# Keys weighted as the stationary operand, and masked score windows in 64-row tiles, in a two-batch recurrent attention and feed-forward kernel

## The chip, the cores and the metric

One Trainium2 chip, all 8 cores. Each core computes 2 of the 16 batch rows by itself; the cores exchange nothing. The metric is the device time of the slowest core in microseconds, the median of several executions. A core has TensorE (PE, with PEld for its weight loads), VectorE (DVE), ScalarE (ACT), GpSimdE (POOL) and SyncE (SP), which work in parallel, each through its own instructions in order, and wait for each other by semaphores.

## The reference

```python
xn = layernorm(x)                                  # (16, 2048, 1024)
# attention, per batch row and per head (16 heads of 64, segments of 64 rows, 32 segments)
scores = q @ k.T / 8, causal
att_t = softmax(scores where the key's segment is the query's or the one before it)
out_t = att_t @ v
att = softmax(scores)                              # all causal keys
awc = att * exp(index_decays)                      # one factor per row within a segment
pcs = awc.sum(rows of a segment)                   # (32 segments, 2048 keys)
w[r] = sum over earlier segments r' < r of mega**(r-1-r') * pcs[r']
w = w / (w.sum over the segment's rows' keys + 1e-5)
kv[r] = sum over keys s of w[r, s] * outer(k[s], v[s])       # (32, 64, 64)
out_lin[r] = q[r] @ kv[r]
y = sigmoid(mix) * out_t + (1 - sigmoid(mix)) * out_lin
s = y @ Wc.T
g = silu(down(silu(gate(xn)) * up(xn)))   # int weights / 127
out = x + s * g
```

## The kernel before

A core does its two batch rows one after the other. A row has three stages: layernorm and the projections q, k, v (to DRAM), a main stage, and an output stage (`y @ Wc.T`, times g, plus x), which for the first row overlaps with the next row's layernorm. The main stage takes most of the time, and the change is there.

The main stage is one loop over `i` of 17 steps with 32 half-steps `hs` each, written out for each engine in the same order. Step `i` does the scores of head `i`, the second half of the work of head `i - 1` (all that needs the softmax's sums), and a share of the feed-forward part. Each half-step ends on PE with four feed-forward matmuls of 512 columns (gate and up, L1654) or, in 32 of every 128 half-steps, six (down projection, L1675). These 32 run from half-step 24 of i = 3, 7, 11 and 15 to half-step 23 of the step after it.

Scores of a head come in units, one in most half-steps, given by the table `UNITS`. A unit goes into one of three PSUM slots: PE writes it, DVE takes the row maximum, ACT the exponential with its row sum (each exponential with an accumulator is followed by a short read of it), and then the slot is free for the next unit of that slot, some three half-steps on. Kinds of units:

- "H", a piece: 128 queries against up to 1024 earlier keys (`pe_piece`, L1510, with a small mask matmul L1515; DVE L1177; ACT L895).
- "W", a window: the keys of the own and the preceding segment for several chunks of 128 queries. Before: four windows a head (half-steps 0, 7, 15, 21), each four chunks of 192 keys, which PE computes as four matmuls of 64 rows (L1493) and four mask matmuls of the full array (L1497); DVE takes four maxima in one reduce (L1167), ACT four exponentials of 192 columns (L884) into `Ew`.
- "T", a transpose: POOL scales `Ew` by the softmax's sums into `Ews` (L423), PE transposes it (L1558 and L1561), ACT copies it (L912) into `EwT`. Four a head (half-steps 25, 29 and, for the head before, 5 and 11).

The second half for head `i - 1`: pcs (PE L1540, weights `Call`, at half-steps 31, 0, 2, 3), its copy (ACT L922), one matmul to w (L1574, half-step 5), its copy `w2` (ACT L927, half-step 6). Then the kv sums in 24 bands, one for 128 keys and one half of the segments (`jp`): DVE multiplies `w2` by v (L1272) into one of eight buffers `vwb`, PE contracts over the 128 keys with k as stationary 128x64 operand (L1590 for segments in the lower 64 output partitions, L1593 for the upper). DVE makes them at half-steps 7 to 14 (jp = 1) and 17 to 20 (jp = 0), PE uses them at 9 to 16 and 23, 24. At half-steps 20 and 28 `pe_y` adds q times kv (L1616) and the windows' share (L1625, L1627); ACT copies y (L942) and stores it.

Other names: ACT L962 is the tanh of a gate, which DVE L1287 (the gate's product) needs and PE waits for at its next use of `ps_x`; L935 copies kv; ACT L903 is the small exponential `f`.

## Time and profile before

| | |
|---|---|
| median of 3 executions | 2637.62 us (2637.1 to 2793.78) |
| profiled execution, its slowest core (3) | span 2640.7 us (the others 2622.1 to 2636.0) |
| busy: PE, DVE, ACT, POOL | 2345.1, 1635.2, 1338.6, 340.0 us |
| matmuls, DVE and ACT instructions | 17760, 2919, 3235 |
| granted clock of PE, mean of the core | 0.963 |

The span is counted from the first to the last instruction of the core. Busy times are unions, so of matmuls that run beside or into each other each moment counts once; a matmul's own duration (379 ns for 512 columns) is longer than the distance to the next.

### The profile page before, as it was taken

To read this page: it belongs to the slowest core of one execution; us is meant where nothing else is said; L and a number is where in the kernel's file an instruction comes from. 1 tells how busy PE (TensorE), PEld (TensorE's weight loads), DVE (VectorE), ACT (ScalarE), POOL (GpSimd) and SP (SyncE) were. 2 spreads that over 40 slices of the span, in tenths; PEclk is the share of its full clock that TensorE was granted. 3 is DMA by queue.
4 is the path that set the end of the run, shared out by engine and by line. 5 is a ranking of instruction groups with operands and counts; after the bars stand their busy time and mean duration, and the time that the engine had idled before them with its cause. 6 is when DMAs were issued, how large, how long until landed. Compare 5 with 4: busy or idle time off the path is not lost.

```text
span 2640.7 us, 53722 instructions; the slowest of 8 cores (2622.1 to 2640.7 us)
## 1 busy us (share of the span) xinstructions
PE 2345.1 (89%) x17760; PEld 1005.4 (38%) x17760; DVE 1635.2 (62%) x2919; ACT 1338.6 (51%) x3235; POOL 340.0 (13%) x279
## 2 busy tenths in 40 slices
PE   4897799899999999997869979999999999999977
PEld 2443333333334333333335433433333333433333
DVE  5333687477767767883434227776786788577622
ACT  2235566366656656663113346665665566566510
POOL 0000121110010111001230001011001101110115
PEclk9997899899999999998989979999999999999988
DMA  8896986653345435425695463444434433344158
GB/s 211 196 255 152 218 212 160 148 147 119 104 127 154 131 111 162 117 69 146 232 320 202 160 161 113 135 121 149 128 102 139 133 117 102 120 154 126 64 177 271
DMA packets 174124, 407.05 MB, mean 154 GB/s; under 512 B 50976, under 2 KB 81952, under 8 KB 172192
## 3 DMA queue, kind: packets, MB, share of 16 engines
q1 hardware_dynamic: 141744, 330.19, 41.9%
q0 software_dynamic: 14384, 37.76, 8.1%
q10 hardware_dynamic: 17728, 35.66, 4.3%
q8 instruction: 152, 2.49, 0.4%
q14 instruction: 116, 0.95, 0.1%
HBM read 323.85 MB, written 109.05 MB: 164 GB/s over the span
## 4 chain that ended last, share of the span: by engine, by line
PE 52%; DVE 18%; issue 11%; DMA 11%; ACT 6%; ACTq 1%; DVEq 1%; SPq 0%; POOL 0%; POOLq 0%
PE ps_xy L1654 13%; PE ps_xy L1675 12%; DVE nm L1177 6%; DVE pool L1272 6%; PE ps_s L1398 4%; PE ps_s L1413 3%; DMA pool<-scr_wd 3%; PE ps_pm L1540 2%; PE ps_xy L1398 2%; PE ps_s L1510 2%; ACT pool L884 2%; DMA kD<-pool 2%; PE ps_s L1497 2%; PE ps_pm L1590 2%; DVE nm L1167 1%
## 5 line engine op out<-in xcount | busy, mean ns | idle before, releaser
L1654 PE MATMUL ps_xy<-pool 128*128 128x512 bf16 x3072 | 794.2, 382 | 33.5 <-DVE pool L1287 21.8
L895 ACT ACTIVATE pool<-ps_s,nm 128x1024 bf16<-128x1024 f32 (+4 forms) x480 | 478.4, 997 | 417.7 <-DVE nm L1177 413.3
L1177 DVE TENSOR_REDUCE nm<-ps_s 128x1 f32<-128x1024 f32 (+4 forms) x480 | 510.0, 1063 | 159.8 <-PE ps_s L1515 142.5
L1675 PE MATMUL ps_xy<-pool 128*128 128x512 bf16 x1536 | 381.0, 388 | 56.0 <-DMA pool<-scr_wd 30.7
L1272 DVE TENSOR_TENSOR pool<-pool 128x1024 bf16<-128x1024 bf16 (+8 forms) x768 | 365.6, 518 | 26.5 <-PE ps_pm L1593 21.9
L1654 PEld LDWEIGHTS ps_xy<-pool 128*128 128x128 bf16 x3072 | 247.1, 98 | 348.6 <-issue 145.7
L423 POOL TENSOR_TENSOR pool<-pool,rt 128x768 bf16<-128x768 bf16 x128 | 191.0, 1508 | 1289.5 <-DVE rt L1228 1289.2
L884 ACT ACTIVATE pool<-ps_s,nm 128x192 bf16<-128x192 f32 x512 | 208.6, 419 | 196.9 <-DVE nm L1167 193.9
L1287 DVE SCALAR_TENSOR_TENSOR pool<-pool,ps_xy 128x512 f32<-128x512 f32 x192 | 132.0, 687 | 171.1 <-ACT pool L962 163.4
L1510 PE MATMUL ps_s<-pool 64*128 64x512 bf16 (+3 forms) x928 | 190.1, 373 | 40.8 <-ACT pool L884 33.7
L1675 PEld LDWEIGHTS ps_xy<-pool 128*128 128x128 bf16 x1536 | 135.2, 99 | 234.5 <-issue 105.7
L1593 PE MATMUL ps_pm<-pool 128*64 128x512 bf16 (+4 forms) x768 | 215.5, 359 | 0.0
L1398 PE MATMUL ps_s<-pool 128*128 128x512 bf16 x688 | 159.3, 388 | 23.1 <-DVE pool L1090 14.1
L1167 DVE TENSOR_REDUCE nm<-ps_s 128x4 f32<-128x768 f32 x128 | 119.8, 936 | 88.6 <-PE ps_s L1497 88.3
L895 ACT ACTIVATE pool<-ps_pm,nm 128x128 bf16<-128x128 f32 (+3 forms) x224 | 116.5, 520 | 83.3 <-DVE nm L1177 82.0
L1590 PE MATMUL ps_pm<-pool 128*64 128x512 bf16 (+4 forms) x512 | 139.9, 337 | 19.3 <-DVE pool L1272 9.9
L1297 DVE TENSOR_TENSOR pool<-pool,ps_xy 128x512 bf16<-128x512 f32 x192 | 131.9, 687 | 27.1 <-PE ps_xy L1654 9.2
L1305 DVE SCALAR_TENSOR_TENSOR pool<-pool,ps_xy 128x512 bf16<-128x512 f32 x64 | 44.0, 687 | 167.4 <-ACT pool L969 167.3
L1510 PEld LDWEIGHTS ps_s<-pool 64*128 64x128 bf16 x928 | 47.6, 93 | 245.1 <-issue 245.1
L912 ACT ACTIVATE pool<-ps_pm 128x768 bf16<-128x768 bf16 x128 | 103.2, 806 | 67.9 <-PE ps_pm L1561 67.9
L962 ACT ACTIVATE pool<-ps_xy 128x512 f32<-128x512 f32 x192 | 114.8, 598 | 2.1 <-PE ps_xy L1654 2.1
L1177 DVE TENSOR_REDUCE nm<-ps_pm 128x1 f32<-128x128 f32 (+3 forms) x224 | 106.1, 474 | 5.0 <-PE ps_pm L1515 5.0
(125 smaller groups left out, 2707.5 us busy)
## 6 DMA issues: line engine op xcount, KB each, us to landing
pool<-scr_gu SPq DMA_DIRECT2D x168, 512.0 KB, 3.7
pool<-scr_wd SPq DMA_DIRECT2D x56, 768.0 KB, 8.8
pool<-x SPq DMA_DIRECT2D x44, 512.0 KB, 8.8
...
```

The costliest lines, as they stand in the source:

```text
L423: g.tensor_tensor(out=self.Ews[q % 2].rearrange("p (c m) -> p c m", c=4)[:, :, 64:256], in0=self.Ew[:, 1024 * q:1024 * q + 1024].rearrange ...
L884: inst = a.activation(out=self.Ew[:, 256 * j + 64:256 * j + 256], in_=self.ring[sl][:, o:o + 192], func=AF.Exp, bias=self.nm[hp][:, 32 + j ...
L895: a.activation(out=self.E[:, e0:e0 + w], in_=self.ring[sl][:, 0:w], func=AF.Exp, bias=self.nm[hp][:, j:j + 1], accum_out=self.acc[hp][:, j ...
L1167: ch.did(v.tensor_reduce(out=self.nm[n % 2][:, 32 + 4 * q:36 + 4 * q].rearrange("p (k j) -> p k j", k=2), in_=ps, axis=AXX, op=ALU.max, ne ...
L1177: ch.did(v.tensor_reduce(out=self.nm[n % 2][:, j:j + 1], in_=self.ring[sl][:, 0:w], axis=AXX, op=ALU.max, negate=True), s["mx"], NPC * n + ...
L1272: ch.did(v.tensor_tensor(out=self.vwb[n % NVB][:, (lo - 16 * jp) * 64:1024] .rearrange("p (r e t) -> p r e t", e=32, t=2), in0=w.unsqueeze ...
L1398: mm = t.matmul(ps[:, 512 * k:512 * k + 512], self.wqk_sb[p][:, D * j + 128 * dc:D * j + 128 * dc + 128], self.xn[:, c0:c0 + 512], start=d ...
L1510: mm = t.matmul(ps[:, 512 * k:512 * k + e], qd[rb:rb + 64, 128 * c:128 * c + 128], kd[rb:rb + 64, m0 + 512 * k:m0 + 512 * k + e], start=Tr ...
L1590: mm = t.matmul(self.ps_m[0:64, 64 * (lo - b0):512], kt, self.vwb[n % NVB][:, 64 * (lo - b0):512], start=M == 0, stop=M == 8 * jp + 3)
L1593: mm = t.matmul(self.ps_m[64:128, 64 * (l1 - b0 - 8):512], kt, self.vwb[n % NVB][:, 64 * (l1 - b0):1024], start=M == 0, stop=M == 8 * jp + ...
L1654: mm = t.matmul(ps, self.wgu[U % NWG][:, 1024 * part + 128 * dc:1024 * part + 128 * dc + 128], self.xb[:, 512 * dc:512 * dc + 512], start= ...
L1675: mm = t.matmul(ps, self.h[:, 512 * hc + 128 * tc:512 * hc + 128 * tc + 128], self.wd[:, 512 * hc:512 * hc + 512], start=hc == 0, stop=hc ...
```

## The change

The kv sums swap their operands. DVE now multiplies `w2` by k, two segments to a 128-wide block (`kwb`); each block is the stationary 128x128 operand of one matmul against the 64 columns of v. A band starts at segment 2m in place of 2m + 1, so that it holds whole pairs of segments. kv of an even segment thus stands in the lower 64 partitions and of the odd one next to it in the upper, so y, its store, the output rows (two 64-row blocks a tile, with their x, g and out transfers in halves) and `pe_y` are permuted alike. There are 136 such matmuls a head for 24 bands.

The windows come as two units (half-steps 0 and 15) of eight chunks with 128 keys each: for the upper 64 queries both segments of the chunk, for the lower 64 queries the chunk's first segment and, in the free 64 columns, the segment before. Every matmul is then one of a 64x64 tile, and so are the masks (one triangle `tri_sb`, four matmuls of four blocks of 64 columns). Transposes go in two units of eight 128x128 (half-steps 5 and 25), POOL scales in two, and `pcs` has 16 more matmuls a head as the two halves of a chunk have columns of their own. A copy of v shifted by one chunk in its upper 64 partitions, `vsh`, is loaded for the even segments. `hu_sb` and small DVE tiles move into the pool; `hu_sb` is loaded at the main stage's start and PE waits for it. The clearing of `Ew` and `Ews` falls away.

```diff
-         (5, 2, "T", 2, 0), (6, 0, "H", 14, 1), (7, 1, "W", 1, 0), (8, 2, "H", 2, 0), (9, 0, "H", 13, 0),
+         (5, 2, "T", 1, 0), (6, 0, "H", 14, 1), (8, 2, "H", 2, 0), (9, 0, "H", 13, 0), (10, 1, "H", 13, 1),
...
-        out.append((pos, 3, c % 4, c // 4, 1, c))
+        out.append((pos, "even", c % 4, c // 4, 0, c))
+        out.append((pos, "odd", c % 4, c // 4, 0, c))
...
-        out.append((1, m, max(16, 2 * m + 1), 7 + m // 2, 9 + m // 2))
+        out.append((1, m, max(16, 2 * m), 7 + m // 2, 9 + m // 2))
...
+        sy.dma_start(out=self.hu_sb, in_=self.c_hu).then_inc(s["hu"], 16)
         self.sp_block(sy, b, 0)
...
+            sy.dma_start(out=self.vsh[p % 2][0:64, :], in_=self.vD[b, p][0:64, :]).then_inc(s["lk%d" % (p % 2)], 16)
+            sy.dma_start(out=self.vsh[p % 2][64:128, 128:L],
+                         in_=self.vD[b, p][64:128, 0:L - 128]).then_inc(s["lk%d" % (p % 2)], 16)
...
+                if i == 16 and c == 14:
+                    sy.wait_ge(s["y"], 2 * H * (b + 1))
...
+                    for u in range(2, 4):
+                        self.sp_gf(sy, b, u)
...
-        for kk in range(4):
-            j = 4 * q + kk
-            o = self.wtile(kk)
-            inst = a.activation(out=self.Ew[:, 256 * j + 64:256 * j + 256], in_=self.ring[sl][:, o:o + 192],
+        for kk in range(8):
+            j = 8 * g + kk
+            inst = a.activation(out=self.Ew[:, 128 * j:128 * j + 128], in_=self.ring[sl][:, 128 * kk:128 * kk + 128],
...
+        for kk in (0, 4, 1, 5, 2, 6, 3, 7):
+            c = PERM[8 * g + kk]
+            o, c0, rb = 128 * kk, 128 * c, 64 * (kk // 4)
+            q, k = self.qd[n % 2][rb:rb + 64, :], self.kd[n % 2][rb:rb + 64, :]
+            t.matmul(ps[64:128, o:o + 128], q[:, c0 + 64:c0 + 128], k[:, c0:c0 + 128], start=kk % 4 == 0, stop=False,
+                     tile_position=(rb, 64))
+            t.matmul(ps[0:64, o:o + 64], q[:, c0:c0 + 64], k[:, c0:c0 + 64], start=kk % 4 == 0, stop=False,
+                     tile_position=(rb, 0))
...
+        for half in range(2):
+            for bank in range(2):
...
+                mm = t.matmul(dst[cb:cb + 64, :, cb:cb + 64], self.id_sb[rb:rb + 64, rb:rb + 64], tri, start=False,
+                              stop=True, tile_position=(rb, cb))
...
-            kt = self.kt[p % 2][:, 128 * M + vo:128 * M + vo + 64]
...
+            v = self.v[p % 2][:, 128 * M + vo:128 * M + vo + 64]
+            for j in range(lo // 2, 8 * jp + 8):
+                j0 = j - 8 * jp
+                mm = t.matmul(self.ps_m[:, 64 * j0:64 * j0 + 64], self.kwb[n % NKB][:, 128 * j0:128 * j0 + 128], v,
+                              start=M == 0 and j0 == 0, stop=M == 8 * jp + 7)
```

PE at half-steps 10 and 11, before (a piece, two bands, the feed-forward matmuls; a T unit, two bands):

```order
1309 L1510 MATMUL ps_s<-pool 128x512
1310 L1510 MATMUL ps_s<-pool 128x128
1311 L1515 MATMUL ps_s<-hm_sb,hu_sb 128x64
1312 L1590 MATMUL ps_pm<-pool 64x512
1313 L1593 MATMUL ps_pm<-pool 64x512
1314 L1590 MATMUL ps_pm<-pool 64x512
1315 L1593 MATMUL ps_pm<-pool 64x512
1316 L1654 MATMUL ps_xy<-pool 128x512 x4
1317 L1558 MATMUL ps_pm<-id_sb,pool 128x64 x4
1318 L1561 MATMUL ps_pm<-id_sb,pool 128x128 x4
```

The same place now:

```order
1032 L1526 MATMUL ps_s<-pool 128x512
1033 L1526 MATMUL ps_s<-pool 128x128
1034 L1531 MATMUL ps_s<-hm_sb,pool 128x64
1035 L1605 MATMUL ps_pm<-pool 128x64 x16
1036 L1662 MATMUL ps_xy<-pool 128x512 x4
1037 L1605 MATMUL ps_pm<-pool 128x64 x16
1038 L1662 MATMUL ps_xy<-pool 128x512 x4
```

The pairs of 64-row outputs became sixteen matmuls with all 128 output rows, the shape of the feed-forward ones behind them, and the T unit of half-step 11 is gone.

ACT from half-step 14 to 19, before (a piece, the window, `f`, a piece, the copy of kv, a piece, the tanh, a piece):

```order
391 L895 ACTIVATE pool,acc<-ps_s,nm 128x384
392 L884 ACTIVATE pool,acc<-ps_s,nm 128x192 x4
393 L903 ACTIVATE f<-diff 128x24
394 L895 ACTIVATE pool,acc<-ps_s,nm 128x1024
395 L935 ACTIVATE pool<-ps_pm 128x512
396 L895 ACTIVATE pool,acc<-ps_pm,nm 128x384
397 L962 ACTIVATE pool<-ps_xy 128x512
```

The same place now:

```order
190 L908 ACTIVATE pool,acc<-ps_s,nm 128x384
191 L897 ACTIVATE pool,acc<-ps_s,nm 128x128 x8
192 L916 ACTIVATE pool<-pool 128x24
193 L908 ACTIVATE pool,acc<-ps_s,nm 128x1024
194 L947 ACTIVATE pool<-ps_pm 128x512
195 L908 ACTIVATE pool,acc<-ps_pm,nm 128x384
196 L974 ACTIVATE pool<-ps_xy 128x512
```

Eight exponentials of 128 columns stand where four of 192 stood, ahead of the same rows.

ACT from half-step 20 to 23, before (a piece, the copy of y, the window, the tanh, two stores, two pieces):

```order
400 L895 ACTIVATE pool,acc<-ps_pm,nm 128x512
401 L942 ACTIVATE pool<-ps_pm 128x512
402 L884 ACTIVATE pool,acc<-ps_s,nm 128x192 x4
403 L962 ACTIVATE pool<-ps_xy 128x512
404 L950 DMA yD<-pool 64x512 x2
405 L895 ACTIVATE pool,acc<-ps_s,nm 128x1024
```

The same place now:

```order
199 L908 ACTIVATE pool,acc<-ps_pm,nm 128x512
200 L954 ACTIVATE pool<-ps_pm 128x512
201 L974 ACTIVATE pool<-ps_xy 128x512
202 L962 DMA yD<-pool 64x512 x2
203 L908 ACTIVATE pool,acc<-ps_s,nm 128x1024
```

The window ahead of the tanh is gone.

## Rows read from the trace of the kernel before

**Rows 1.** The page, busy us (share of the span) and instructions:

```profile
PE 2345.1 (89%) x17760; PEld 1005.4 (38%) x17760; DVE 1635.2 (62%) x2919; ACT 1338.6 (51%) x3235; POOL 340.0 (13%) x279
```

**Rows 2.** Stretches, start:end and length, busy us of each engine, PEclk, DMA share:

```profile
867.52:883.21 15.69, 14.82 (x87) 5.33 (x87) 15.26 (x26) 9.45 (x25) 0.00 (x0) 1.00 0.20 68
883.21:901.94 18.73, 16.86 (x123) 6.82 (x123) 16.59 (x36) 12.87 (x39) 3.07 (x2) 1.00 0.28 91
901.94:924.66 22.72, 22.04 (x253) 10.24 (x253) 13.87 (x25) 14.78 (x35) 2.89 (x2) 1.00 0.56 147
2277.80:2295.66 17.86, 17.71 (x102) 6.48 (x101) 14.39 (x26) 9.91 (x26) 1.08 (x2) 1.00 0.43 159
2295.66:2316.70 21.04, 20.58 (x141) 8.38 (x140) 13.91 (x27) 11.91 (x36) 4.24 (x4) 1.00 0.09 22
```

**Rows 3.** The chain of waits, half-step 28 to 5: start us, us, what:

```profile
906.73 0.39 PE ps_pm L1616 x16
...
909.10 1.73 PE ps_xy L1654 x8
...
919.28 1.09 DVE nm L1177
...
921.56 0.50 ACT pool L922
```

**Rows 4.** Timeline of PE: start us, us, instructions in a row:

```profile
700.43 1.04 PE L1654 MATMUL ps_xy<-pool 128*128 128x512 bf16 x4
...
701.40 0.33 PE L1510 MATMUL ps_pm<-pool 64*128 64x384 bf16 x1
...
901.94 0.27 PE L1558 MATMUL ps_pm<-id_sb,pool 64*128 64x64 bf16 x4
902.15 0.40 PE L1561 MATMUL ps_pm<-id_sb,pool 128*128 128x128 bf16 x4
902.38 1.03 PE L1654 MATMUL ps_xy<-pool 128*128 128x512 bf16 x4
```

**Rows 5.** Groups by shape: count, busy us, mean ns, idle before:

```profile
L1177 DVE TENSOR_REDUCE nm<-ps_s 128x1 f32<-128x1024 f32 x256 | 311.6, 1217 | 71.9 <-PE ps_s L1515 54.6 <-PE ps_s L1510 16.8
...
L1272 DVE TENSOR_TENSOR pool<-pool 128x1024 bf16<-128x1024 bf16 x288 | 185.4, 681 | 4.6 <-ACT pool L927 4.6
...
L1167 DVE TENSOR_REDUCE nm<-ps_s 128x4 f32<-128x768 f32 x128 | 119.8, 936 | 88.6 <-PE ps_s L1497 88.3 <-issue 0.3
...
L1561 PEld LDWEIGHTS ps_pm<-id_sb,pool 128*128 128x128 bf16 x512 | 29.7, 99 | 6.8
L1272 DVE TENSOR_TENSOR pool<-pool 128x576 bf16<-128x576 bf16 x64 | 28.8, 450 | 0.0
...
L895 ACT ACTIVATE pool<-ps_pm,nm 128x128 bf16<-128x128 f32 x64 | 23.4, 366 | 2.3 <-DVE nm L1177 1.2
```

**Rows 6.** Timeline of ACT and PE after the window of half-step 15:

```profile
885.73 0.42 ACT L884 ACTIVATE pool<-ps_s,nm 128x192 bf16<-128x192 f32 x1 [1.46 <-DVE nm L1167]
...
888.11 0.39 PE L1510 MATMUL ps_s<-pool 64*128 64x512 bf16 x2
```

**Rows 7.** Timeline of PE, half-steps 21 and 24, idle before in brackets:

```profile
893.11 0.34 PE L1493 MATMUL ps_s<-pool 64*128 64x192 bf16 x4
...
893.73 1.03 PE L1654 MATMUL ps_xy<-pool 128*128 128x512 bf16 x4
...
899.60 0.37 PE L1510 MATMUL ps_s<-pool 64*128 64x512 bf16 x2 [0.40 <-ACT pool L884]
...
900.95 1.02 PE L1654 MATMUL ps_xy<-pool 128*128 128x512 bf16 x4 [0.42 <-DVE pool L1287]
```

**Rows 8.** Half-steps 7 to 14 of step 4, first batch row, columns as in Rows 2:

```profile
486.47:521.41 34.94, 23.05 (x102) 7.37 (x101) 14.56 (x26) 10.12 (x26) 2.77 (x4) 0.76 0.89 188
```

**Rows 9.** DMA issues: count, KB each, median us from issue to landing:

```profile
hu_sb<-c_hu SPq DMA_DIRECT2D x1, 32.0 KB, 8.8
```

More of the change, by code:

```diff
@@ L259, in _alloc_sbuf @@
         self.E = carve(E_LEN + 384, BF16)
-        self.Ew = carve(16 * 256, BF16)
-        self.Ews = [carve(1024, BF16) for _ in range(2)]
-        assert self.at <= 85 * 1024
-        self.EwT = carve(6 * 768, BF16)
+        self.Ew = carve(16 * 128, BF16)
+        self.Ews = carve(1024, BF16)
+        self.vsh = [carve(L, BF16) for _ in range(2)]
+        self.EwT = carve(3 * 1024, BF16)
         self.pcs_sb = carve(512, BF16)
         self.w2 = carve(1024, BF16)
-        self.vwb = [carve(1024, BF16) for _ in range(NVB)]
+        self.kwb = [carve(1024, BF16) for _ in range(NKB)]
         self.kv_sb = [carve(512, BF16) for _ in range(2)]
         self.y_st = [carve(512, BF16) for _ in range(2)]
+        self.nmin = carve(8, F32)
+        self.diff = [carve(24, F32) for i in range(2)]
+        self.f = [carve(24, F32) for i in range(2)]
+        self.facc = carve(24, F32)
+        self.fr = carve(24, F32)
+        self.rr = carve(16, F32)
+        self.hu_sb = carve(128, BF16)
         assert self.at <= x_at
@@ L347, in pool_program @@
             g.wait_ge(s["lntr"], NCH * (b + 1))
-            for par in range(2):
-                g.memset(self.Ews[par], 0.0)
-            g.memset(self.Ew, 0.0).then_inc(s["su_p"], 1)
-            g.wait_ge(s["su_p"], 3 + b)
             self.barrier(g, 2 * b)
@@ L642, in sp_main @@
                 if i == 16 and c == 7:
-                    sy.wait_ge(s["ewt"], 4 * H * (b + 1))
+                    sy.wait_ge(s["ewt"], 2 * H * (b + 1))
                     for j in range(2):
                         sy.wait_ge(s["go%d" % j], 16 * (16 * b + 12))
-                    for u in range(4):
+                    for u in range(2):
                         self.sp_gf(sy, b, u)
@@ L651, in sp_main @@
                         self.sp_yf(sy, b, k)
+                if i == 16 and c == 14:
+                    sy.wait_ge(s["y"], 2 * H * (b + 1))
+                    for j in range(2):
+                        sy.wait_ge(s["go%d" % j], 16 * 16 * (b + 1))
+                    for u in range(2, 4):
+                        self.sp_gf(sy, b, u)
     def sp_cast(self, sy, kind, u, part):
@@ L931, in act_second @@
                 k = 2 * m + (1 if jp == 1 else 2)
-                a.wait_ge(s["kv"], NVW * m + end)
+                a.wait_ge(s["kv"], NKW * m + end)
                 if m > 0:
@@ L1120, in dve_main @@
         s = self.sem
-        v.wait_ge(s["su_p"], 3 + b)
+        if b == 0:
+            v.wait_ge(s["su_p"], 2)
         for i in range(17):
@@ L1528, in pe_pcs @@
             o *= 128
-            if part < 2:
+            if part in (0, 1):
                 e0 = E_OFF[PERM[pos]] + 128 * kb
@@ L1554, in pe_ewt @@
         else:
[L1555 to L1561 removed]
+            t.wait_ge(s["ex"], NPC * (n + 1))
+        for kk in range(8):
+            mm = t.matmul(self.ps_pb[:, 128 * kk:128 * kk + 128], self.Ews[:, 128 * kk:128 * kk + 128],
                           self.id_sb, start=True, stop=True, is_transpose=True)
@@ L1689, in _consts @@
     c_hu = np.where(first & (i[None, :] < 64), 1.0, 0.0)
-    off = j[None, :] - 64
-    ok = (off <= i[:, None]) & ~(up & (j[None, :] < 64))
-    c_wm = np.where(ok, 0.0, NEG)
-    c_wm0 = np.where(ok & (j[None, :] >= 64), 0.0, NEG)
+    c_tri = np.where(j[None, :] > i[:, None] % 64, NEG, 0.0)
+    c_neg = np.full((128, SEG), NEG)
     same = i[:, None] // 32 == i[None, :] // 32
```

310 lines of the change are left out of this document (141 added, 169 removed), and 8 rows, old and new, of the table UNITS.

## The prediction

> **What bounds the kernel now.** I read the page first [rows 1]: TensorE busy 89%, VectorE 62%, ScalarE 51%. That looks like a TensorE bound, and an average hides the places where it isn't one. So I cut one head (57.14 us; from half-step 24 of i = 3, 7, 11, 15 on, 32 half-steps have the down projection with six matmuls each, all others gate and up with four) at half-steps 7, 15, 25 and 7 again, in the table by stretch [rows 2]. Its first three rows are those stretches of a gate/up head. Half-steps 7 to 14 take 15.69 us with VectorE busy 15.26: VectorE sets the pace there. Half-steps 15 to 24 take 18.73 us, VectorE 16.59, TensorE 16.86: they wait for each other. Only half-steps 25 to 38 (22.72 us, VectorE 13.87) are TensorE's. With the down projection the same 18 half-steps take 17.86 and 21.04 us with VectorE at 14.39 and 13.91: TensorE's. The chain of waits says the same [rows 3]: in half-steps 3 to 5 it runs over a maximum and the copy L922, not over matmuls.
>
> So a saving on TensorE is worth its size in six heads, and much less in 24; there I follow the order of the engines.
>
> **TensorE, part by part.** A run of four feed-forward matmuls before a unit of another tile shape takes 0.97 us (700.43 to 701.40) where eight in a row take 1.73, or 0.87 for four [rows 3, 4]: a change of tile shape costs about 0.10 us.
> Windows: 0.62 us (893.11 to 893.73) and 0.10 to enter, four times 0.72 = 2.9 us [rows 4, 7]. New: 24 matmuls in 64x64 tiles and 4 masks of 256 columns, twice. L1616 alone issues 64x64 tiles now, on two diagonal quadrants, 16 in 0.39 us with the shape change, so 0.018 each [rows 3, 4]; that gives 0.43 for 24, and without any overlap it is 16 x 0.029 + 8 x 0.056 = 0.91. The masks are 0.11 (four quadrants at once; 0.216 us for 512 columns) to 0.43. The tile changes add 0.20. Bounds are 0.74 to 1.54 for a window; I take 0.75, nearest to L1616. Saving 2.9 - 1.5 = 1.4 us a head, at worst -0.2.
> Transposes (T): 0.44 us and 0.10, four times, 2.2 us [rows 4]. New: two of 8 x 0.056 (four L1561 in 0.23) without a change of shape: 0.9. Saving 1.3.
> kv sums: the 24 bands are now pairs of matmuls that run beside each other in two column halves: 16 full pairs at 0.216 (1.73 / 8) and eight shorter ones worth four, 4.3 us, and ten half-steps with one more change of shape, 1.0. New: 136 matmuls of 128x128 weights and 64 columns. No row has that. Below: L1558 (64 rows, 128 columns of weights, 64 moving) has 0.029, 0.21 us for four with the change after them. Above: L1561 (128x128 weights, 128 moving) has 0.056. I take 0.029, as both have 128-column weights and 0.056 is just what 128 columns take to stream: 3.9 us. Saving 1.4; at 0.056 a loss of 2.3.
> pcs: 16 more matmuls of 64 columns, 0 to 0.029 each, 0.4 taken, as they stand behind the 128-column one in the same column group. y: 0.1 saved. vsh is two half-height loads more per two heads, on DMA engines that are 20 to 56% busy [rows 2]: hidden, as it is asked for together with v, a head ahead of its use. Uncovered it holds back the first product of a head, by what its landing is late.
> Sum: 1.4 + 1.3 + 1.4 - 0.4 + 0.1 = 3.8 us less a head; with window and kv sums at their worst ends 1.5 us more than before.
>
> **VectorE and ScalarE.** VectorE loses 4 x 0.94 and gains 2 x 1.22 (the 1024-wide maximum), -1.3 us; of the 24 products, 15 get 64 columns more, (681 - 450) / 448 x 64 = 0.033 us each, +0.5, half of it in half-steps 7 to 14 [rows 5]. ScalarE: one window now is 4 exponentials of 0.42 us, 0.4 apart, 1.6 us [rows 6]. A 128-column one takes 366 ns [rows 5], so 0.35 apart, 2.8 us for eight. **A window becomes 1.2 us longer on ScalarE and 0.28 on VectorE**, and everything queued behind it (the exponential of the next piece, the tanh, the next one) is 1.5 us later.
>
> **Where that lands in a gate/up head.** I carry the shift of each engine (new minus before) forward from half-step 15.
> Half-steps 15 to 20: the maximum ends 0.28 later. ScalarE's first exponential began at 885.73 and the fourth ended 1.6 later; TensorE took the slot again at 888.11 [rows 6]. New they end at 885.73 + 0.28 + 2.8 = 888.8, so half-step 18 begins 0.8 late, although TensorE is there earlier. The pieces of half-steps 16 and 17 are 1.2 late on ScalarE, and half-step 20 begins 0.9 late.
> Half-step 21: its window and matmuls are gone (0.72), and with that half-step 22 is back at about 0. VectorE's queue still puts half-step 23 at +0.6.
> Half-steps 23 and 24: here before loses most. The maximum of the window of 21 (0.94) stands ahead of the piece's, its exponentials hold the slot (TensorE idles to 899.60) and the tanh behind them, and that one the feed-forward matmuls till 900.95 [rows 7]: 0.40 + 0.42 of idle that the rows name, and 0.36 + 0.3 of the sequencer's ahead of them. All of that (1.5) and 0.2 of kv work go: half-step 25 begins at +0.6 - 1.7 = -1.1.
> Half-step 27 waited for a T copy behind ScalarE's late queue, -0.5; half-step 29 loses its T, 0.5, partly eaten by the copy of y: -1.9 at half-step 31.
> Half-steps 0 to 6: the window of eight takes back. The chain runs window, next piece, tanh, the maximum at 919.28, the copy L922 at 921.56, a matmul, L927 and the first product; the two with times are in [rows 3]. All of these move by 0.28 + 1.2 - 0.36 (ScalarE stood idle that long ahead of the next piece) + 0.1 (pcs) - 1.9 = -0.7, L927 by -0.5, as the T copy ahead of it is 0.2 wider. Between L927 and the product VectorE had the maximum of the window at 7 (0.94); without it the product begins at -1.0.
> Half-steps 7 to 14: VectorE's own pace, +0.27.
> Sum: **57.14 becomes 56.4, 0.75 us gained of 3.8.** The rest becomes idle time of TensorE.
>
> **The sum.** 24 heads x 0.75 = 18. Six down-projection heads x 3.8 = 23: their half-steps are 0.43 longer, so the queue of a window fits into the three that it has. If it doesn't, they gain as the others do, 4.5 in all. The first and last steps of i, without windows or without kv sums, 4 for both batches. Off that: in the first batch, head 4 spends 34.94 us on half-steps 7 to 14 where its like takes 17.86, under DMA at 89% [rows 2, 8]; what was gained before is swallowed, 4.5. hu_sb is now loaded behind the barrier, and TensorE waits for it before the first window: at its old place it landed after 8.8 us behind other loads [rows 9], 0 to 8.8 here, 2.5 taken because the queue is empty after the barrier, twice, 5. Out rows in 64-row halves: twice the DMAs to issue on SyncE and ScalarE, and two g loads asked for only after the last y, behind the y loads on SyncE's queue; 0 to 4, 2 taken. Together 45 - 11.5 = 33.5 us. The profiled execution's span (2640.7) is 3.1 us over the median of 2637.6, so the shares hold for it: **2604 us**, 1.3% faster. 2% is about what a measurement of this kernel tells from no change.
>
> **The rivals.**
> *More comes through.* My ledger puts the window's 1.5 us in the chain twice. If queues give way (the maxima of other pieces go ahead, y's copy hides) and a gate/up head gives half of the 3.8 us, it is 24 x 1.9 + 27 - 11.5 = 61: 2577. For it: VectorE is idle 2.1 of 18.73 us in half-steps 15 to 24 [rows 2]. Against: the chain of [rows 3].
> *No recovery at half-step 21.* If half-steps 22 to 24 wait for VectorE anyway, the gain of 1.7 there is lost and a gate/up head costs 0.9 more than now: 24 x 0.9 - 27 + 11.5 = +6, 2644. It decides if the waits at 899.60 and 900.95 stay [rows 7].
> *Slower: the weights set the pace of the kv sums.* At 0.056 us a matmul, 136 cost 3.7 more. Half-steps 9 to 16 have 100 of them, beside eight times 0.97 of feed-forward and about 1.8 of pieces: 12.5 us of TensorE at 0.029, 15.2 at 0.056, against VectorE's 15.26 - 0.94 + 0.27 = 14.6, so +0.6; half-steps 23 and 24 pay 1.0; the down-projection heads and the two ends all of it: 24 x 1.6 + 8 x 3.7 = 68, less 33.5: 2672. It turns a gain to a loss from 0.042 us on.
> *Weight loads don't overlap at all.* A 128x128 load is recorded with 99 ns [rows 5]. One for each kv matmul, back to back, adds 136 x (0.099 - 0.029) = 9.4 us a head, 7.3 where TensorE idles 14.6 - 12.5 in half-steps 9 to 16: 24 x 7.3 + 8 x 9.4 - 33.5 = +217, 2855. Against it: four L1561 with their loads take 0.23 us [rows 4]. The Trainium skill (TensorE: Matmul & The Clock Gate, "LDWEIGHTS (loading the stationary operand)") gives a load as its columns over 1.2 GHz, 107 ns here, an estimate that would make 136 of them 14.5 us a head if nothing hid them. By that rule, the trace agrees on the length of one load and not on the pace of several.
>
> **How the numbers follow.** Forecast 0.55 (its own range 2580 to 2628), more comes through 0.22, no recovery 0.09, weight pace 0.10, no overlap 0.04. Under 2585 us lie 0.08 of the forecast and 0.16 of the second case: faster 0.24. Over 2690: 0.07. Within 2%: 0.69. The range 2558 to 2670 takes in the first three cases nearly whole and the nearer half of the fourth.
>
> **What would show it.** In the changed profile: kv matmuls (ps_pm, 128*128, 64 columns) about 0.03 us apart; window units near 0.75 us; TensorE's busy time down by some 100 us but the span by a third of that; a new wait of TensorE for the window's exponentials at half-step 18, none at 24; L922 still awaited; the head at 56.4 us, 15.5, 17.6 and 23.2 in the stretches of [rows 2], and the down-projection ones shorter by 1.9 and 1.6 us. I am wrong if the windows' queue is cheaper than drawn (then half-step 18 doesn't wait), or if a kv matmul takes over 0.04 us.

## The result, and the profile after

The changed kernel takes **2668.9 us** (median of 4 runs, 2662.0 to 2706.4) against 2637.4 for the kernel before on the same chip: ratio **1.0113** (95% interval 1.0094 to 1.0132), 1.1% slower. The forecast was 2604, 1.3% faster. A run far above the median, as the 2706 here, had one die at a lower clock; ratios leave such runs out.

The page of the profiled execution, slowest core (answers to [rows 1]):

```profile
span 2669.9 us, 60644 instructions; the slowest of 8 cores (2639.3 to 2669.9 us)
PE 2243.9 (84%) x21600; PEld 1043.9 (39%) x21600; DVE 1631.6 (61%) x2855; ACT 1263.9 (47%) x3171; POOL 260.4 (10%) x209
```

TensorE is busy 101 us less, near the 100 of the forecast, and the span is 29 us longer. VectorE is busy almost as long as before, though the forecast took 1.3 - 0.5 = 0.8 us a head (26 us) from it.

The same stretches as in [rows 2], half-steps 7, 15, 25 and 7 again of the same gate/up head (core 7), and below them the two of the down-projection head; columns are start:end, length, busy us of each engine, granted clock, DMA:

```profile
871.74:887.29 15.55, 13.23 (x137) 6.11 (x135) 14.51 (x25) 7.29 (x15) 0.00 (x0) 1.00 0.22 69
887.29:909.00 21.71, 17.53 (x165) 7.75 (x165) 18.11 (x35) 13.04 (x41) 1.90 (x1) 0.84 0.25 74
909.00:931.67 22.67, 21.44 (x281) 10.22 (x280) 13.17 (x24) 14.58 (x42) 1.93 (x1) 1.00 0.54 153
...
2293.21:2310.02 16.81, 15.94 (x153) 7.51 (x151) 13.77 (x25) 8.04 (x17) 1.08 (x2) 1.00 0.49 173
2310.02:2331.12 21.10, 18.60 (x184) 8.29 (x183) 13.86 (x27) 11.73 (x36) 3.01 (x3) 1.00 0.09 23
```

The first stretch is as forecast (15.5), the third better than forecast (23.2). Half-steps 15 to 24 are the loss: 21.71 us where 17.6 were forecast and 18.73 stood before; their mean granted clock is 0.84. In the down-projection head the first stretch is 1.05 us shorter than before where 1.9 were forecast, and the second is no shorter (21.10 against 21.04) where 1.6 were forecast. What happens in them, on VectorE, GpSimd and TensorE (timelines: start, us, instructions in a row, idle time before):

```profile
897.56 0.22 DVE L1241 TENSOR_SCALAR rt<-pool,tw_col 128x8 f32<-128x8 f32 x1
897.68 2.41 DVE L1284 TENSOR_TENSOR pool<-pool 128x512 bf16<-128x512 bf16 x2
900.19 0.69 DVE L1309 TENSOR_TENSOR pool<-pool,ps_xy 128x512 bf16<-128x512 f32 x1
```

```profile
897.98 1.90 POOL L420 TENSOR_TENSOR pool<-pool,rt 128x1024 bf16<-128x1024 bf16 x1 [36.79 <-DVE rt L1241]
```

```profile
898.84 0.39 PE L1526 MATMUL ps_s<-pool 64*128 64x512 bf16 x2
901.03 1.02 PE L1662 MATMUL ps_xy<-pool 128*128 128x512 bf16 x4 [1.80 <-DVE pool L1309]
...
904.54 1.90 PE L1662 MATMUL ps_xy<-pool 128*128 128x512 bf16 x4
906.37 0.60 PE L1526 MATMUL ps_s<-pool 64*128 64x512 bf16 x2
...
907.44 1.73 PE L1662 MATMUL ps_xy<-pool 128*128 128x512 bf16 x4
```

VectorE makes rt, and rt releases GpSimd's scaling of the window's weights (L420), now one instruction of 1024 columns. VectorE's next two kv products, 512 and 384 columns, should take 0.68 us together and take 2.41: the second starts with the scaling and ends 0.2 us after it. Behind it stands the h product L1309, and behind that, after 1.80 us idle, the feed-forward matmuls of half-step 22. Then the same four matmuls that took 1.02 us take 1.90 and 1.73: the granted clock has gone from 1.00 to 0.50, that is from 2.4 to 1.2 GHz.

```profile
898.84:902.60 3.76, 1.41 (x8) 0.44 (x8) 3.66 (x9) 0.93 (x3) 1.04 (x1) 0.93 0.00 0
902.60:904.50 1.90, 1.73 (x28) 1.44 (x29) 1.60 (x3) 1.12 (x3) 0.00 (x0) 0.50 0.15 33
904.50:906.37 1.87, 1.87 (x9) 0.49 (x7) 0.12 (x1) 1.36 (x4) 0.00 (x0) 0.50 0.20 45
```

The two parts of this loss aren't equally regular. In another head of the same core (half-steps 15 to 24 of i = 2, second batch) TensorE waits just as long for h, and the clock stays:

```profile
1699.89:1718.86 18.97, 14.79 (x166) 6.56 (x166) 17.67 (x35) 12.18 (x40) 1.89 (x1) 1.00 0.22 67
```

```profile
1713.50 1.02 PE L1662 MATMUL ps_xy<-pool 128*128 128x512 bf16 x4 [1.80 <-DVE pool L1309]
```

The groups by shape show that the held product is in every head (64 are two a head, one of them beside the scaling):

```profile
L1284 DVE TENSOR_TENSOR pool<-pool 128x384 bf16<-128x384 bf16 x64 | 72.4, 1131 | 0.0
L420 POOL TENSOR_TENSOR pool<-pool,rt 128x1024 bf16<-128x1024 bf16 x64 | 122.1, 1908 | 1443.0 <-DVE rt L1241 1443.0
L1605 PE MATMUL ps_pm<-pool 128*128 128x64 bf16 x4352 | 208.0, 198 | 45.6 <-DVE pool L1284 32.5 <-ACT pool L954 6.1 <-issue 1.7
```

The last row settles the unknown on which two rivals hung: 4352 kv matmuls with 208.0 us of busy time, and 28 to 29 ns from one start to the next in a row of them. The weights didn't set a slower pace.

There is one more new wait in half-steps 15 to 24, at half-step 18, for the eight exponentials; the forecast had this half-step begin 0.8 us late:

```profile
890.63 1.04 PE L1662 MATMUL ps_xy<-pool 128*128 128x512 bf16 x4
893.33 0.39 PE L1526 MATMUL ps_s<-pool 64*128 64x512 bf16 x2 [1.67 <-ACT pool L897]
```

And two outside the heads: into the output stage, and into each main stage.

```profile
2579.85 0.44 PE L1635 MATMUL ps_pm<-pool 128*64 128x64 bf16 x16
2589.16 1.44 PE L1376 MATMUL ps_s<-pool 128*128 128x512 bf16 x3 [8.86 <-SPq L301]
```

```profile
1568.84 0.28 PE L1501 MATMUL ps_s<-pool 64*64 64x128 bf16 x1 [6.28 <-DMA pool<-c_hu]
```

**Where 29 us came from**, each part from the start of the same matmuls in both traces (core 3 before, core 7 after): up to half-step 25 of the first step -1; from there to half-step 7 of i = 1, and from half-step 7 to 24 of i = 16, in both batches, -7; the 30 full heads between +17; from the end of the first batch's to half-step 25 of the second's first step +8; the last batch's end +12.

### The profile page after: what moved, and what is told of

It is laid out like the page before. It is cut to its first block, busy times and chain, and to the rows that moved or that the text cites. A ratio compares the mean times of both kernels' runs of the same rounds, so it can differ in the third digit from the quotient of the medians.

```text
span 2669.9 us, 60644 instructions; the slowest of 8 cores (2639.3 to 2669.9 us)
## 1 busy us (share of the span) xinstructions
PE 2243.9 (84%) x21600; PEld 1043.9 (39%) x21600; DVE 1631.6 (61%) x2855; ACT 1263.9 (47%) x3171; POOL 260.4 (10%) x209
## 4 chain that ended last, share of the span: by engine, by line
PE 49%; DVE 19%; issue 12%; DMA 11%; ACT 6%; SPq 1%; DVEq 1%; ACTq 1%; POOL 0%; POOLq 0%
PE ps_xy L1662 13%; PE ps_xy L1683 9%; DVE pool L1284 9%; DVE nm L1190 7%; PE ps_s L1410 5%; PE ps_pm L1605 3%; PE ps_pm L1559 3%; DMA pool<-scr_wd 3%; PE ps_s L1425 3%; PE ps_s L1526 2%; PE ps_xy L1410 2%; ACT pool L897 2%; PE ps_s L1376 1%; PE ps_xy L1425 1%; DMA kD<-pool 1%
## 5 line engine op out<-in xcount | busy, mean ns | idle before, releaser
L1284 DVE TENSOR_TENSOR pool<-pool 128x1024 bf16<-128x1024 bf16 (+7 forms) x768 | 422.6, 594 | 38.1 <-PE ps_pm L1605 20.1
L1683 PE MATMUL ps_xy<-pool 128*128 128x512 bf16 x1536 | 375.2, 386 | 50.3 <-DMA pool<-scr_wd 33.5
L1662 PEld LDWEIGHTS ps_xy<-pool 128*128 128x128 bf16 x3072 | 256.5, 99 | 348.5 <-issue 141.9
L420 POOL TENSOR_TENSOR pool<-pool,rt 128x1024 bf16<-128x1024 bf16 x64 | 122.1, 1908 | 1443.0 <-DVE rt L1241 1443.0
L897 ACT ACTIVATE pool<-ps_s,nm 128x128 bf16<-128x128 f32 x512 | 179.7, 376 | 172.9 <-DVE nm L1179 172.9
L1605 PE MATMUL ps_pm<-pool 128*128 128x64 bf16 x4352 | 208.0, 198 | 45.6 <-DVE pool L1284 32.5
L1605 PEld LDWEIGHTS ps_pm<-pool 128*128 128x128 bf16 x4352 | 165.8, 101 | 132.1 <-issue 120.3
L1683 PEld LDWEIGHTS ps_xy<-pool 128*128 128x128 bf16 x1536 | 136.3, 99 | 206.3 <-issue 73.8
L1410 PE MATMUL ps_s<-pool 128*128 128x512 bf16 x688 | 160.8, 391 | 19.9 <-DVE pool L1102 12.7
L1309 DVE TENSOR_TENSOR pool<-pool,ps_xy 128x512 bf16<-128x512 f32 x192 | 132.1, 688 | 69.8 <-PE ps_xy L1662 55.6
L1179 DVE TENSOR_REDUCE nm<-ps_s 128x8 f32<-128x1024 f32 x64 | 76.3, 1192 | 79.3 <-PE ps_s L1513 79.3
L1376 PE MATMUL ps_s<-pool 128*128 128x512 bf16 x352 | 90.4, 420 | 37.3 <-DMA pool<-yD 19.8
L1559 PE MATMUL ps_pm<-pool,Call 128*32 128x256 bf16 (+2 forms) x3936 | 104.1, 236 | 13.4 <-issue 12.4
```

What stands on the lines that cost most here:

```text
L897: inst = a.activation(out=self.Ew[:, 128 * j:128 * j + 128], in_=self.ring[sl][:, 128 * kk:128 * kk + 128], func=AF.Exp, bias=self.nm[hp][ ...
L1284: ch.did(v.tensor_tensor(out=self.kwb[n % NKB][:, (lo - 16 * jp) * 64:1024] .rearrange("p (r e t) -> p r e t", e=32, t=2), in0=w.unsqueeze ...
L1309: ch.did(v.tensor_tensor(out=self.h[:, 512 * (u % NHC):512 * (u % NHC) + 512], in0=self.ag, in1=self.ps_y, op=ALU.mult), s["a"], 2 * U + 2)
L1410: mm = t.matmul(ps[:, 512 * k:512 * k + 512], self.wqk_sb[p][:, D * j + 128 * dc:D * j + 128 * dc + 128], self.xn[:, c0:c0 + 512], start=d ...
L1559: mm = t.matmul(dst, self.Call[:, c0:c0 + 32], src, start=False, stop=x == PCS_END[g], tile_position=(0, 32 * g))
L1605: mm = t.matmul(self.ps_m[:, 64 * j0:64 * j0 + 64], self.kwb[n % NKB][:, 128 * j0:128 * j0 + 128], v, start=M == 0 and j0 == 0, stop=M == ...
```

## Experiments

Ratios are to the kernel before in runs on the same chip, with 95% intervals; the changed kernel is 1.0113. A difference between two kernels is that of their ratios times 2640 us, uncertain by some 5. Medians of three stretches (half-steps 7 to 14, 15 to 24, 25 to 38, over the 16 gate/up heads of the profiled core that no down projection touches, i = 1 to 14 of both batches) stand with the runs where they decide. They are 15.68, 18.74, 22.72 before and 15.62, 20.48, 22.87 after.

The 20.48 is a mixture. Over the six cores whose matmul records are complete, half-steps 15 to 24 stand 96 times in each trace. Before, all 96 have the clock at 1.00, median 18.74. After, 33 have it, median 19.09; 53 have a mean clock of 0.91 or 0.92, median 20.36; and 10 have 0.84 or 0.85, median 21.69. The head shown above is one of these ten. In the lines of these kernels numbers are up to 3 higher than above.

### 1. The scaling behind the products

```
         if 2 * n + q > 0:
             g.wait_ge(s["ewt"], 2 * n + q)
+        if q == 0 and n > 0:
+            g.wait_ge(s["kw"], NKW * n)
```

> The changed kernel (2668.9 us), except that GpSimd's first scaling of a head's window weights (half-step 20) also waits for the last kv product of the head before, so that it runs beside maxima and not beside products. Theory A, GpSimd holds VectorE up: the product of 384 columns in half-step 19 takes 2.07 us beside the scaling and 0.35 alone, the h product of half-step 20 stands behind it, and the feed-forward matmuls of half-step 22 wait some 1.9 us for h. Then VectorE's busy time falls by 50 us, the mean of the 384-column product falls from 1131 to some 360 ns, the wait at half-step 22 goes, and 24 gate/up heads win 1.0 to 1.7 us each: 2630 to 2645 us. Theory B, the queue of the window of eight exponentials on ScalarE and VectorE is what makes half-steps 15 to 24 long: h is late whatever the product does, and the time stays within 6 us of 2669, with VectorE idle where the product was.

Measured: 2603.65 us, **0.9863** (0.9847 to 0.9879), 66 us faster than the changed kernel, more than theory A gave. Stretches: 15.64, 17.38, 22.88. The same head:

```profile
858.92:876.25 17.33, 14.79 (x166) 6.55 (x166) 16.02 (x35) 12.27 (x40) 1.90 (x1) 1.00 0.24 74
```

```profile
L1286 DVE TENSOR_TENSOR pool<-pool 128x384 bf16<-128x384 bf16 x64 | 22.5, 351 | 0.0
```

```profile
869.27 0.68 DVE L1286 TENSOR_TENSOR pool<-pool 128x512 bf16<-128x512 bf16 x2
870.06 0.69 DVE L1311 TENSOR_TENSOR pool<-pool,ps_xy 128x512 bf16<-128x512 f32 x1
...
871.94 1.22 DVE L1192 TENSOR_REDUCE nm<-ps_s 128x1 f32<-128x1024 f32 x1
```

```profile
872.17 1.90 POOL L422 TENSOR_TENSOR pool<-pool,rt 128x1024 bf16<-128x1024 bf16 x1 [39.62 <-DVE pool L1286]
```

The two products take 0.68 us, VectorE starts h 0.8 us after rt, the clock stays at 1.00 and the four matmuls at 1.02. The scaling now runs beside a maximum out of PSUM, and that takes its 1.22 us all the same. VectorE's busy time falls by 49 us, from 1631.6 to 1582.7.

On the profiled cores the stretch is 3.1 us shorter (20.48 to 17.38). The same 96 stretches as above divide this loss: 78 of them now have the clock at 1.00, with a median of 17.37. At that clock the difference is 19.09 - 17.37 = 1.72 us, and VectorE was held for 1.73 us in the first head above (2.41 less 0.68). The rest is the lower clock, which 63 of 96 stretches had and 18 have now: from half-step 23 to 25 the head above needs 6.4 us (902.60 to 909.00) and this one 3.8 (872.46 to 876.25).

### 2. The g loads behind the barrier

```
-                if i == 16 and c == 14:
-                    ...
-                    for u in range(2, 4):
-                        self.sp_gf(sy, b, u)
```
(and in `sp_out`, behind the barrier, the wait on the g stores and the two loads)

> The changed kernel, except that the two g loads that SyncE issues ahead of the barrier of the output stage, after waiting for the last g store to land, come behind that barrier. Theory A: TensorE's last matmuls of the head stage and its first ones of the output stage are 5.6 us further apart than before, since SyncE comes late to the barrier (5.8 us of a store, 2 us of four issues); then the output stages of both batches win 3 to 5 us each, 2659 to 2663 us. Rival: the y loads set the start of that stage and the wait only changes its name: within 3 us of 2669, or later where the g tiles come too late for VectorE's first output products.

Measured: 2654.7 us, **1.0059** (1.0043 to 1.0074), 14 us. The first row of the output stage on core 2:

```profile
2565.34 3.09 PE L1374 MATMUL ps_s<-pool 128*128 128x512 bf16 x7 [2.73 <-ACTq L301]
```

TensorE waits 2.73 us at the barrier, not 8.86, and 2.75, not 8.57, at that of the first batch: 12.0 us together, of 14. Both are above the 3 to 5 each that I expected.

### 3 and 4. One exponential for a window

```
-        for kk in range(8):
-            j = 8 * g + kk
-            inst = a.activation(out=self.Ew[:, 128 * j:128 * j + 128], ...
+        j = 8 * g
+        inst = a.activation(out=self.Ew[:, 128 * j:128 * j + 1024], in_=self.ring[sl], ...
```

> The changed kernel with one exponential of 1024 columns and one bias for a window in place of eight of 128 columns (seven of the eight row sums and maxima are left out of the computation; 1.1 instead of 3.0 us of ScalarE a window). Theory A (waits of two separate causes): the wait at half-step 18 (1.7 us) goes, the one at half-step 22 behind the slowed product stays, 24 heads win 1.0 to 1.6 us: 2630 to 2645. Theory B (the window's queue carries both waits): 24 heads win 2.5 us or more and the six heads with a down projection some 1: 2600 or below. Rival C (VectorE's total sets the pace of a head, 48 of 59 us busy): neither wait matters, within 8 us of 2669.

> Experiments 1 and 3 together: scaling behind the products and one exponential for a window (seven of eight row sums and maxima left out). If the two waits have separate causes (A), the gains add up: 24 x (1.3 + 1.3) and some 8 us from the other heads, about 2598 us, and TensorE's idle time in half-steps 15 to 24 is under 1 us. If B, it is as the experiment with one exponential alone. If C (VectorE's total), 2650 or above.

Both leave out seven of the eight row sums and maxima of a window, so their output isn't that of the reference; they show what the queue costs and are no repair. Measured: 2644.0 us, **1.0021** (1.0002 to 1.004), and with the late scaling 2577.5 us, **0.9749** (0.9728 to 0.977). Alone 24 us, on top of experiment 1 30 us, and 66 + 24 = 90 against 96 measured together: within the uncertainty two separate causes, as theory A had it. But the gain isn't where the wait is. With the late scaling the stretches are 15.70, 17.25, 22.04 against 15.64, 17.38, 22.88: half-steps 15 to 24, with the wait at half-step 18, give 0.13 us, and the window at the head's start 0.84.

### 5. The scaling in two instructions

```
+        for k in range(2):
+            inst = g.tensor_tensor(
+                out=self.Ews[:, 512 * k:512 * k + 512]...,
+                in0=self.Ew[:, 1024 * q + 512 * k:1024 * q + 512 * k + 512]..., ...
```

> The changed kernel with each of GpSimd's two scalings of 1024 columns a head cut into two instructions of 512 columns, back to back and at the old place (2668.9 us without this, 2604 with the scaling behind the products). Theory A, VectorE is held for one GpSimd instruction and gets in between two: the 384-column product beside it takes about 0.35 + 0.9 instead of 2.07 us, h comes 0.8 us earlier, and a third to a half of the 65 us comes back: 2635 to 2650. Theory B, VectorE is held until GpSimd has nothing queued: the product stays at 2.0 us or more and the time within 8 us of 2669.

Measured: 2642.8 us, **0.9996** (0.9982 to 1.001), 31 us of the 66.

```profile
L421 POOL TENSOR_TENSOR pool<-pool,rt 128x512 bf16<-128x512 bf16 x128 | 134.9, 1073 | 1410.7 <-DVE rt L1244 1410.6
L1287 DVE TENSOR_TENSOR pool<-pool 128x384 bf16<-128x384 bf16 x64 | 46.7, 730 | 0.0
```

Twice 730 less 351 is 1.11 us for the product beside the scaling, about one scaling's 1.07, although the second follows at once. VectorE is held for one GpSimd instruction and gets in between two. The Trainium skill (SBUF — State Buffer, "Who interferes with whom") says that a VectorE instruction with two SBUF inputs contends with a GpSimd one that reads SBUF, that the port pair which they share is an exclusive lock, and, of VectorE's 2-port modes, that whoever issues first has the pair for the whole instruction while the other blocks. By that rule the held time follows the length of one GpSimd instruction, and the runs agree: the product beside a scaling ends with it, after about 1.9 us with 1024 columns and 1.1 with 512, and a maximum that reads PSUM takes its 1.22 us beside one.

### 6 and 11. The kernel before with the same wait

```
+        if q == 0 and n > 0:
+            g.wait_ge(s["vw"], NVW * n)
```

> The kernel before with the same wait as experiment 1: its first scaling (half-step 20, two instructions of 768 columns in a row, 3.07 us) starts only after the kv products of half-step 20. There the scaling held VectorE's two small products L1232 and L1248 (0.66 and 0.99 instead of 0.17 and 0.28 us for the pair), 1.2 us a head, and no kv product. If what helped the changed kernel was only a flaw that the kernel before shares, this one gains as much, 50 us or more. If the change made the collision (theory A), it gains what the 1.2 us are worth where VectorE and TensorE wait for each other: 10 to 30 us, 2610 to 2628. If the scaling, now 1.5 to 3 us later, is missed by the transposes of half-step 25, nothing: within 5 us of 2638.

> The kernel of experiment 6 (kernel before, first scaling behind the products of half-step 20) once more, as its interval, 0.981 to 0.989 of before, is too wide to tell it from the changed kernel with the same wait (0.985 to 0.988). Stretches of its trace sum to 56.0 us a gate/up head against 56.2, and to 62.7 against 60.8 with the down projection: if these are all, it is some 6 to 12 us slower than experiment 1 less what its shorter output stages give back (14 us): 0.983 to 0.989 of before. If the windows and transposes that the change took off TensorE are worth what the forecast had, 0.99 or more.

Measured: 2609.6 us, 0.9851 (0.9808 to 0.9894), and again 2592.4 us, **0.982** (0.9806 to 0.9834). It gains 47 us: more than the 10 to 30 that I expected. Stretches of the second run: 15.68, 17.52, 22.72, the second of them in a head:

```profile
868.83:886.35 17.52, 16.78 (x124) 6.80 (x124) 15.39 (x36) 12.85 (x39) 2.89 (x2) 1.00 0.25 76
```

The kernel before had the collision as well, but on small operations and in two pieces:

```profile
894.22 0.66 DVE L1232 TENSOR_TENSOR fr<-f,rr 128x24 f32<-128x24 f32 x1
...
895.40 0.99 DVE L1248 TENSOR_TENSOR Call<-fr,eid 128x24 bf16<-128x24 f32 x2
```

```profile
893.19 3.07 POOL L423 TENSOR_TENSOR pool<-pool,rt 128x768 bf16<-128x768 bf16 x2 [32.47 <-DVE rt L1228]
```

With the wait the groups by shape read 172 and 191 ns for these two where they read 352 and 336 before, and 248 for the 192-column product where it was 405: (0.18 x 2) + (0.145 x 4) + (0.157 x 2) = 1.25 us of VectorE a head, and half-steps 15 to 24 are 1.22 us shorter. So the same place cost 1.2 us before and 1.7 after at the full clock, or 3.1 with the lower clock that only the changed kernel had there. TensorE's waits of half-step 24 [rows 7] are gone in this run too, with its fourth window still in place:

```profile
884.28 0.39 PE L1512 MATMUL ps_s<-pool 64*128 64x512 bf16 x2
...
885.35 1.02 PE L1656 MATMUL ps_xy<-pool 128*128 128x512 bf16 x4
```

The comparison without it is experiment 1 against 11: the change is then 0.4% slower, and with experiment 2, which takes out its own flaw in the output stage, the same (0.9823 against 0.982).

### 7. Both repairs

> Experiments 1 and 2 together (scaling behind the products, two g loads behind the barrier). If the causes are separate the gains add: 2669 - 65 - 14 = 2590 us. If the end of the head stage, now earlier, meets the same store landing, up to 6 us less of it: 2596.

Measured: 2596.7 us, **0.9823** (0.9804 to 0.9843). 11 us under experiment 1, where the loads alone gave 14. In this run the start of the first batch's output stage shows what is late next; TensorE waits for the y tiles:

```profile
1253.62 8.93 PE L1376 MATMUL ps_s<-pool 128*128 128x512 bf16 x32 [3.83 <-DMA pool<-yD]
```

### 8. The second window at half-step 24

```
-         (15, 0, "W", 1, 0), ... (24, 0, "H", 6, 0),
+         (15, 0, "H", 6, 0), ... (24, 0, "W", 1, 0),
```

> As the run before, and the second window (eight exponentials) changes places with a piece of 768 columns: it stands in half-step 24 instead of 15, in the same slot, which is next wanted in half-step 28. In half-step 15 its 3.0 us of exponentials keep TensorE from the slot in half-step 18 for 1.7 us; one exponential in its place gained 26 us on top of experiment 1. Theory A (what costs is that the slot is wanted three half-steps on, where VectorE and TensorE are both near full): the wait at half-step 18 goes and none of over 0.5 us comes at half-steps 26 to 28: 15 to 30 us below the run before, about 2568 us. Theory B (what costs is the 3.0 us of ScalarE's queue, the tanh and copies behind it, wherever it stands): the wait moves to the copy of half-step 25 and the tanh of 27, and the time stays within 6 us of the run before or rises.

Measured: 2646.4 us, **1.0011** (0.9998 to 1.0024), 50 us slower than experiment 7. Stretches: 15.46, 17.16, 25.71. The wait at half-step 18 is gone and half-steps 15 to 24 give 0.2 us for it; half-steps 25 to 38 pay 2.8. Of these, 2.1 are there at the full clock too (42 of 96 stretches, median 24.97, against 22.87 in experiment 7); the others have a mean clock of 0.94 or less. On TensorE and ScalarE at half-steps 26 and 27:

```profile
904.42 1.04 PE L1662 MATMUL ps_xy<-pool 128*128 128x512 bf16 x4
907.55 0.21 PE L1526 MATMUL ps_pm<-pool 64*128 64x128 bf16 x1 [2.09 <-ACT pool L925]
```

```profile
903.11 0.37 ACT L897 ACTIVATE pool<-ps_s,nm 128x128 bf16<-128x128 f32 x1 [1.31 <-DVE nm L1179]
...
905.52 0.40 ACT L897 ACTIVATE pool<-ps_s,nm 128x128 bf16<-128x128 f32 x1
...
906.34 1.07 ACT L925 ACTIVATE pool<-ps_pm 128x1024 bf16<-128x1024 bf16 x1
```

The copy of the transposed weights (L925) stands behind the eight exponentials, and TensorE waits 2.09 us for the slot that it frees. Theory B held: at this place, where TensorE has little idle time, the queue costs its wait in full.

### 9 and 10. The first window at half-step 9, or 12

```
-UNITS = [(0, 0, "W", 0, 0), ... (9, 0, "H", 13, 0), ...
+UNITS = [(0, 0, "H", 13, 0), ... (9, 0, "W", 0, 0), ...
+        if n > 0 and PIDX[("H", c, part)] == 0:
+            a.wait_ge(s["pcs"], 4 * (n - 1) + 2)
```

> Experiment 7 (0.982 of before), and the head's first window changes places with the piece of 1024 columns of half-step 9: its eight exponentials stand in half-steps 9 to 12, where ScalarE is busy 7.4 of 15.8 us, and no longer at the head's start, where the next piece, the tanh and the copies stand behind them (half-steps 25 to 38: ScalarE 15.3 of 23.1 us). Theory A (the loss to the window's queue is at the head's start): half-steps 25 to 38 fall by 0.6 us to 22.4, half-steps 7 to 14 stay at 15.8 with VectorE's 14.5, 10 to 20 us less: 0.975 to 0.979 of before. Theory B (slot 0 is wanted again three half-steps on, at 12, and TensorE waits there 1.7 us as it does at half-step 18): half-steps 7 to 14 become 1 us longer, the time is within 6 us of experiment 7 or above.

> As the run before, with the window at half-step 12, its slot wanted next at half-step 15 by the second window. Theory A: as at half-step 9, 0.975 to 0.979 of before. Theory B: the maximum of the second window and all behind it come 1 us later, half-steps 15 to 24 grow from 17.4 to over 18 us, within 6 us of experiment 7 or above.

Measured: 2579.1 us, **0.9778** (0.9763 to 0.9792), and 2610.0 us, **0.9872** (0.9851 to 0.9893). At half-step 9 the stretches are 15.97, 17.38, 21.75 (core 0, which has all its records): the head's start gives 1.1 us, half-steps 7 to 14 take back 0.3. A head on that core:

```profile
844.10:860.33 16.23, 13.33 (x164) 6.39 (x162) 14.52 (x25) 9.04 (x29) 0.00 (x0) 1.00 0.27 94
...
877.71:899.49 21.78, 21.09 (x255) 9.88 (x254) 13.47 (x25) 13.37 (x27) 1.93 (x1) 1.00 0.63 172
```

TensorE is busy 21.09 of 21.78 us there, nothing is left to wait for. At half-step 12 the exponentials hold the slot that the second window wants at 15: TensorE waits there for L897, and half-steps 7 to 14 take 16.55. That is theory B for that place, though half-steps 15 to 24 stay at 17.7 us on that core, where the theory had over 18. Experiment 9 is the fastest kernel that leaves nothing out, 3.3% under the changed one and 2.2% under the one before.

### 12. More work for TensorE

```
+                if jp == 1 and M < 15:
+                    mm = t.matmul(self.ps_m[:, 64 * j0:64 * j0 + 64], self.zero_sb, v, start=False, stop=False)
```

> Experiment 7 (0.982 of before) with TensorE given more to do where the change relieved it: each of 99 kv matmuls of half-steps 9 to 16 has one more behind it, with a 128x128 tile of zeros as weights (nothing is changed in the result), 99 x 0.029 = 2.9 us of TensorE a head. Theory A (what TensorE saves in half-steps 7 to 24 is idle time, as VectorE sets the pace there, busy 14.5 of 15.8 us and 16.0 of 17.4): up to 0.5 us a gate/up head, the down-projection heads all of it (6 x 2.9 = 17), the first and last steps some 4: 0.988 to 0.996 of before. Theory B (TensorE's work counts there): 30 heads x 2.9 = 87 us more, 1.015 of before.

Measured: 2613.8 us, **0.9897** (0.9881 to 0.9914), 20 us over experiment 7. Stretches: 15.59, 17.26, 22.91. Half-steps 7 to 14, with most of the extra matmuls in them:

```profile
848.02:863.54 15.52, 15.27 (x226) 8.54 (x224) 14.65 (x25) 7.28 (x16) 0.00 (x0) 1.00 0.27 95
```

TensorE is busy 15.27 us of the stretch and not 13.3, and the stretch is no longer. The 32 half-steps with down projection, from half-step 24 on, need 71.41 us against 68.87 in experiment 7 (means of the eight on each profiled core), 2.5 of the 2.9; eight times 2.5 is the 20 us. What TensorE saves in half-steps 7 to 16 is idle time in a gate/up head and real in the others.

## Why the prediction was wrong

By its own steps:

- **TensorE, part by part: right.** The kv matmuls start 28 to 29 ns apart where I took 0.029. With the scaling late in both kernels, TensorE is busy 2213.2 us (experiment 7) against 2339.4 (experiment 11): 3.9 us less a head where the ledger had 3.8. That the changed kernel's own 101 us are near the "some 100" is in part chance, as 29 of its 2243.9 go again in experiment 1, where the clock is lower less often. Weight pace and missing overlap, which held 14 in 100, are out.
- **Half-steps 7 to 14: right**, 15.6 against 15.5, for the reason given, VectorE's 14.5; experiment 12 shows it.
- **VectorE's sum: this failed.** I priced maxima and products, and not the instruction that the change merges on another engine: `pool_ews` goes from twice 768 columns to one of 1024, and no sentence of the ledger has it. rt releases it into a product where it had met fr. The ledger says "half-step 22 is back at about 0"; TensorE idles 1.8 us there in the heads shown, and in two of three such stretches the clock is lower for a part. In the stretch it made 1.7 us at the full clock and 3.1 us in the median of the profiled core (20.48 less 17.38), and in the whole kernel 66 us. A head of three such stretches became 59.0 us, where 56.4 were forecast and 57.14 stood before.
- **"Here before loses most": right place, wrong cause.** Of the waits at 899.60 and 900.95 [rows 7] I gave 1.5 us to the window and the tanh. The kernel before loses 1.2 of them by its own scaling (experiment 11: half-steps 15 to 24 at 17.52, and no wait at half-step 24, with the window of half-step 21 still there). All that the change does in this stretch, with that window's removal, is worth 17.52 - 17.38 = 0.14 us without the scaling; what the removal gives by itself was not run.
- So the 2604 us of experiment 1 are no proof of my ledger. The wait alone gives the kernel before 47 us, and the change on top of it costs 11; the difference, 36, happens to be near my 33.5.
- **"No recovery at half-step 21" (2644, 0.09)** is nearest to what came, and by its own test it is out: the waits at 899.60 and 900.95 did not stay, half-step 24 has none (906.37 and 907.44 above). Experiment 11 takes both waits from the kernel before too. Half-step 22 does wait for VectorE, by another mechanism than its queue, and for more: the rival gave a gate/up head 0.9 us more, while half-steps 15 to 24 alone became 1.7 longer in the median of the profiled core.
- **Half-step 18: size off, and of little weight.** It begins 6.04 us after half-step 15 where it began 4.90 after: 1.1 us late, 0.8 forecast. The first exponential starts 0.5 later (3.00 for 2.52), not 0.28, and the eight take 3.0 us, not 2.8. TensorE is there 0.5 earlier than before, so its wait is 1.67. Experiments 4 and 8 take it out for 0.13 and 0.2 us. VectorE is busy 16.0 of 17.4 us there and most likely sets the pace; no run shows that by itself.
- **Half-steps 25 to 38: 22.87 us, near the 23.2.** The queue of eight exponentials was the brake at this place; one exponential gives 0.84 us, another place 1.1.
- **Down-projection heads: 3.8 forecast, 3.7 measured** for the 32 half-steps from 24 on (72.97 to 69.28, means of the eight on the profiled core; 3.3 over the six cores with all records). With both scalings late it is 3.0 (71.89 in experiment 11 to 68.87 in experiment 7).
- **Ends: too low.** Waiting for hu cost 2.1 and 1.9 us (6.61 and 6.28 idle against 4.50 and 4.43), 4.0 together where 5 were forecast. For the output rows I took 2; they cost about 6 at each barrier (8.57 and 8.86 us of idle against 2.75 and 2.73 in experiment 2) and, from its first to its last matmul, 4 in the last output stage (72.6 against 68.2; experiment 2 leaves it at 72.7, and what makes it is open). I named the two loads "behind the y loads on SyncE's queue" and missed what is queued behind them: SyncE's own arrival at the barrier, for which all wait.

The range, 2558 to 2670, just held the time; the sign didn't, and the chance for it (slower at all) was spread over rivals of which none named GpSimd.
